# Layernorm, projection and the heads' first loads moved into the stages that count edges

**Profiler page.** The page is one execution under the profiler, slowest core; times in us unless marked ns, Lnnn a source line. Parts: engine busy times, 40 slices in busy tenths (PEclk is TensorE's granted clock), DMA queues, the critical chain, the costliest instruction groups (busy, mean ns, idle before and its releaser), DMA issues. The chain is left out here.

```text
span 3979.4 us, 69742 instructions
## 1 busy us (share of the span) xinstructions
PE 3475.2 (87%) x27387; PEld 2710.1 (68%) x27388; DVE 2905.3 (73%) x4461; ACT 2380.6 (60%) x3691; POOL 217.9 (5%) x212
## 2 busy tenths in 40 slices
PE   4999748888888898888865999789999999999799
PEld 2555435666666666666654899778887888888577
DVE  6999839999999999999955222366556565655485
ACT  3777628888888888888840011256655665444432
POOL 0000000000000000000001444200000000000010
PEclk9999969999999999999966999899999999999899
DMA  1222331111112311111136898432323322333210
GB/s 47 98 98 98 118 102 51 69 52 66 55 63 107 139 61 57 64 54 66 52 127 201 234 240 233 107 116 100 114 82 114 114 98 81 130 114 120 75 55 33
DMA packets 158629, 398.36 MB, mean 100 GB/s; under 512 B 26555, under 2 KB 104766, under 8 KB 140766
## 3 DMA queue, kind: packets, MB, share of 16 engines
q1 hardware_dynamic: 137592, 368.93, 26.6%
q0 software_dynamic: 13888, 20.07, 2.8%
q10 hardware_dynamic: 6822, 4.85, 0.4%
HBM read 328.61 MB, written 65.19 MB: 99 GB/s over the span
## 5 line engine op out<-in xcount | busy, mean ns | idle before, releaser
L932 PE MATMUL hd_psT<-ident,hd_scores 128*128 128x128 f32 (+1 forms) x5000 | 738.6, 286 | 31.9 <-ACT hd_scores L835 31.9
L844 ACT ACTIVATE hd_probsT<-hd_psT 128x768 f32<-128x768 f32 (+1 forms) x800 | 648.2, 835 | 188.9 <-PE hd_psT L932 187.9
L880 DVE SCALAR_TENSOR_TENSOR hd_scores<-hd_el,hx 128x3136 f32<-128x3136 f32 x200 | 695.7, 3478 | 24.3 <-DMA hd_mask<-mask_dram 18.3
L884 DVE CUSTOM_DVE_ANT_0 hd_scores<-hd_scores,hd_mask 128x3136 f32<-128x3136 f32 x200 | 684.1, 3421 | 8.6
L946 PE MATMUL hd_psO<-hd_probsT,hx 128*32 128x128 f32 (+1 forms) x10000 | 583.5, 286 | 100.5 <-ACT hd_probsT L844 99.7
L932 PEld LDWEIGHTS hd_psT<-ident,hd_scores 128*128 128x128 f32 (+1 forms) x5000 | 544.6, 143 | 185.8 <-issue 183.3
L835 ACT ACTIVATE hd_scores<-hd_scores,hd_negmax 128x1664 f32<-128x1664 f32 (+1 forms) x400 | 640.7, 1602 | 10.6 <-DVE hd_negmax L884 10.4
L1394 PE MATMUL ly_psO<-hx_a,ly_probsT 128*128 128x256 f32 x2500 | 583.6, 381 | 0.0
L1352 ACT ACTIVATE ly_probsT<-ly_psT 128x768 f32<-128x768 f32 (+1 forms) x300 | 249.3, 831 | 469.2 <-PE ly_psT L1383 469.1
L946 PEld LDWEIGHTS hd_psO<-hd_probsT,hx 128*32 128x32 f32 (+1 forms) x10000 | 322.9, 110 | 299.5 <-ACT hd_probsT L844 175.8
L1394 PEld LDWEIGHTS ly_psO<-hx_a,ly_probsT 128*128 128x128 f32 x2500 | 453.6, 189 | 71.3 <-issue 16.6
(11 more groups left out here) (309 smaller groups left out, 3695.7 us busy)
## 6 DMA issues: line engine op xcount, KB each, us to landing
ly_mask<-mask_dram SPq DMA_DIRECT2D x75, 1568.0 KB, 6.7
hd_mask<-mask_dram SPq DMA_DIRECT2D x50, 1568.0 KB, 7.0
moe_w<-in_L_ffn_w SPq DMA_DIRECT2D x144, 512.0 KB
mask_dram<-logc SPq DMA_DIRECT2D x200, 196.0 KB, 1.9
hd_el<-el_dram SPq DMA_DIRECT2D x5, 1568.0 KB, 10.0
hd_el<-el_slope_dram SPq DMA_DIRECT2D x4, 1568.0 KB, 12.9
hd_el<-el_dram ACTq DMA_DIRECT2D x3, 1568.0 KB, 18.4
y_dram<-hd_y_stage POOLq DMA_DIRECT2D x50, 64.0 KB, 6.1
```

Source lines behind the costliest of these rows:

```text
L844: nc.scalar.activation(pT[:, gi % 2, 0:w], psT[gi % 2][:, 0:w], ACT.Copy).then_inc(s_ev, 1)
L880: nc.vector.scalar_tensor_tensor(sc[:, c, :], el[:, h, 0, :], hx[:, b, o:o + 1], el[:, h, 1, :], ALU.subtract, ALU.min).then_inc(s_lk, 1)
L884: nc.vector.tensor_tensor_reduce(out=sc[:, c, :], in0=sc[:, c, :], in1=mask[:, B % 2, :], scale=1.0, scalar=3.0e38, op0=ALU.add, op1=ALU.m ...
L932: last = nc.tensor.transpose(psT[gi % 2][0:r, t * P:(t + 1) * P], sc[:, u % 3, c0:c0 + r], g["ident"][:, :])
```

**Old kernel.**

- median time: 3983.88 us
- time of the profiled execution: 3981.09 us
- its span: 3979.4 us
- granted TensorE clock, mean: 0.952
- PE busy: 3475.2 us (87%)
- DVE busy: 2905.3 us (73%)
- ACT busy: 2380.6 us (60%)
- POOL busy: 217.9 us (5%)
- DMA: 398.36 MB, mean 100 GB/s

**Task.**

```python
def _L0_gnn_ref(x, edge_index, W, a_left, a_right):
    N, H, C = 3125, 8, 32
    loops = jnp.arange(N)
    src = jnp.concatenate([edge_index[0], loops])
    dst = jnp.concatenate([edge_index[1], loops])
    Wh = (x @ W.T).reshape(N, H, C)
    e_left = jnp.einsum('nhc,hc->nh', Wh, a_left)
    e_right = jnp.einsum('nhc,hc->nh', Wh, a_right)
    e = e_left[src] + e_right[dst]
    e = jnp.where(e >= 0, e, 0.2 * e)
    e_max = segment_max(e, dst)
    e_exp = jnp.exp(e - e_max[dst])
    alpha = e_exp / (segment_sum(e_exp, dst)[dst] + 1e-16)
    return segment_sum(Wh[src] * alpha[:, :, None], dst).reshape(N, H * C)
...
x = x + _L0_gnn_ref(_layernorm(x), edge_index, W, a_left, a_right)
```

**Change tried.** The functions for the edge stage and for the first layernorm and projection become one. The node features and the weights are loaded on ScalarE's queue at the start. VectorE normalises three parts of five blocks before it looks for the windows, two after, and forms the codes after that. ScalarE takes over the copies of the turned edge list, the square roots, and the copies of the turned nodes and of their projections. In the counting stage GpSimd's queue loads the heads' first four rows, with their scaled copies, and the first two masks; the diagonal is patched in two parts, the first 1250 entries during the counting, the others in the heads' stage. Below is the core of the diff.

```diff
+def edges_nodes_phase(nc, g, src, dst, x_in, w, a_l, a_r, hx, spare):
...
+            def transpose_x(b):
+                pe.wait_ge(s_n, b + 1)
+                if b >= 2:
+                    pe.wait_ge(s_xc, b - 1)
+                for k in range(2):
+                    last = nc.tensor.transpose(psX[b % 2][:, k * P:(k + 1) * P], x[:, b, k * P:(k + 1) * P], g["ident"][:, :])
+                last.then_inc(s_xT, 1)
+
+            def project(b):
+                pe.wait_ge(s_xc, b + 1)
+                if b >= 2:
+                    pe.wait_ge(s_hc, b - 1)
+                for k in range(2):
+                    last = nc.tensor.matmul(psH[b % 2][:, 0:R], xT[:, b % 2, k, :], wx[:, k, :], start=k == 0, stop=k == 1)
+                last.then_inc(s_h, 1)
+            pe.wait_ge(s_wx, 6)
+            for b in range(NB):
+                transpose_x(b)
+                if b:
+                    project(b - 1)
+            project(NB - 1)
...
+        def _(act):
+            act.dma_start(wn[:, :, :], w.rearrange("(k p) n -> p k n", p=P)).then_inc(s_wn, 16)
...
+                act.dma_start(x[:, b:b + full_, :],
+                              x_in[b * P:(b + full_) * P, :].rearrange("(b p) f -> p b f", p=P)).then_inc(s_x[p], 16)
...
+            act.wait_ge(s_ci, 12)
+            for k, o in enumerate((srcT, dstT)):
+                for q in range(EC):
+                    n = k * EC + q
+                    r = min(P, ET - q * P)
+                    act.wait_ge(s_T, n + 1)
+                    nc.scalar.activation(o[:, q * P:q * P + r], psT[n % 2][:, 0:r], ACT.Copy).then_inc(s_Tc, 1)
+            for k in range(2):
+                act.wait_ge(s_wT, k + 1)
+                nc.scalar.activation(wT[:, k, :], psW[k][:, 0:D], ACT.Copy).then_inc(s_wTc, 1)
...
+            def copy_x(b):
+                act.wait_ge(s_xT, b + 1)
+                if b >= 2:
+                    act.wait_ge(s_h, b - 1)
+                nc.scalar.activation(xT[:, b % 2, :, :].rearrange("p k n -> p (k n)"), psX[b % 2][:, 0:2 * P],
+                                     ACT.Copy).then_inc(s_xc, 1)
+
+            def copy_h(b):
+                act.wait_ge(s_h, b + 1)
+                nc.scalar.activation(hx[:, b, :], psH[b % 2][:, 0:R], ACT.Copy).then_inc(s_hc, 1)
+            for p in range(NPART):
+                part = slice(p * PART, (p + 1) * PART)
+                act.wait_ge(s_mv, p + 1)
+                nc.scalar.activation(rs[:, 1, part], rs[:, 0, part], ACT.Sqrt).then_inc(s_sq, 1)
+                for b in range(p * PART, (p + 1) * PART):
+                    copy_x(b)
+                    if b:
+                        copy_h(b - 1)
+            copy_h(NB - 1)
...
+            def normalise(p):
+                part = slice(p * PART, (p + 1) * PART)
+                dve.wait_ge(s_x[p], 16 if p < NPART - 1 else 32)
+                for b in range(p * PART, (p + 1) * PART):
+                    cs(nc.vector.bn_stats(st[:, b, :], x[:, b, :]))
+                cs.wait()
+                for b in range(p * PART, (p + 1) * PART):
+                    cs(nc.vector.bn_aggr(mv[:, b, :], st[:, b, :]))
+                cs.wait()
+                nc.vector.tensor_scalar(rs[:, 0, part], mv[:, part, 1], 1e-5, None, ALU.add).then_inc(s_mv, 1)
+                dve.wait_ge(s_sq, p + 1)
+                nc.vector.reciprocal(rs[:, 1, part], rs[:, 1, part]).then_inc(s_rs, 1)
+                dve.wait_ge(s_rs, p + 1)
+                for b in range(p * PART, (p + 1) * PART):
+                    nc.vector.tensor_scalar(x[:, b, :], x[:, b, :], mv[:, b, 0:1], rs[:, 1, b:b + 1],
+                                            ALU.subtract, ALU.mult).then_inc(s_n, 1)
...
-            for k, o in enumerate((srcT, dstT)):
-                for q in range(EC):
-                    n = k * EC + q
-                    r = min(P, ET - q * P)
-                    dve.wait_ge(s_T, n + 1)
-                    nc.vector.tensor_copy(o[:, q * P:q * P + r], psT[n % 2][:, 0:r]).then_inc(s_Tc, 1)
-            dve.wait_ge(s_Tc, 2 * EC)
+            for p in range(NPART - 2):
+                normalise(p)
             dve.wait_ge(s_ci, 12)
-            code, cc = g["codes"][:, 0, :], g["codes"][:, 1, :]
-
-            c(nc.vector.tensor_scalar(code, dstT[:, :], float(SA), None, ALU.mult))
-            c.wait()
-            for a in range(1, SA):
-                c(nc.vector.scalar_tensor_tensor(code, srcT[:, :], float(a * SC), code, ALU.is_ge, ALU.add))
-                c.wait()
-
-            c(nc.vector.scalar_tensor_tensor(cc, dstT[:, :], float(-SA), code, ALU.mult, ALU.add))
-            c.wait()
-            c(nc.vector.scalar_tensor_tensor(cc, cc, float(-SC), srcT[:, :], ALU.mult, ALU.add))
             dve.wait_ge(s_mmb, 16)
...
+            for p in range(NPART - 2, NPART):
+                normalise(p)
+            dve.wait_ge(s_Tc, 2 * EC)
...
+            for h in range(HG):
+                for i, rows in enumerate((g["el_dram"], g["el_slope_dram"])):
+                    pool.dma_start(el[:, h, i, :], rows[h:h + 1, 0:NS].broadcast_to([P, NS])).then_inc(s_el, 16)
+            diag = diagonal(g, 0, LOOP_R[0], LOOP_Q)
+            loop = lambda i: lv[:, i, :].rearrange("p (q o) -> p q o", o=1)
+            for j in range(ROWS):
+                pool.wait_ge(s_out[j], 16 * LANDED + 16)
+            pool.dma_start(loop(0), diag, allow_slow_non_contiguous=True).then_inc(s_lin, 16)
+            pool.wait_ge(s_lexp, 1)
+            nc.gpsimd.tensor_scalar(lv[:, 2, :], lv[:, 1, :], 1.0, None, ALU.add).then_inc(s_lone, 1)
+            pool.wait_ge(s_lln, 1)
+            nc.gpsimd.tensor_scalar(lv[:, 3, :], lv[:, 2, :], -1.0, None, ALU.mult).then_inc(s_lneg, 1)
+            pool.wait_ge(s_lneg, 1)
+            pool.dma_start(diag, loop(3), allow_slow_non_contiguous=True).then_inc(s_lout, 16)
+            pool.wait_ge(s_lout, 16)
+            for b in range(2):
+                pool.dma_start(mask[:, b, :], g["mask_dram"][b * P:(b + 1) * P, :]).then_inc(s_first, 16)
+            pool.wait_ge(s_el, 16 * 2 * HG)
+            pool.wait_ge(s_first, 32)
...
+                if w == LOOP_AT:
+                    act.wait_ge(s_lin, 16)
+                    nc.scalar.activation(lv[:, 1, :], lv[:, 0, :], ACT.Exp, scale=-1.0).then_inc(s_lexp, 1)
+                if w == LOOP_AT + 1:
+                    act.wait_ge(s_lone, 1)
+                    nc.scalar.activation(lv[:, 2, :], lv[:, 2, :], ACT.Ln).then_inc(s_lln, 1)
...
-            load_el(sp, 0, 0, 0)
-            for B in range(BLOCKS):
-                if B >= 2:
-                    sp.wait_ge(s_nm, (B - 1) * HG)
+            for B in range(2, BLOCKS):
+                sp.wait_ge(s_nm, (B - 1) * HG)
                 b = B % NB
+                if B == L1_LOOPS // P:
+                    sp.wait_ge(s_lout, 16)
                 sp.dma_start(mask[:, B % 2, :], g["mask_dram"][b * P:(b + 1) * P, :]).then_inc(s_mask[B % 2], 16)
...
-            def slope_el(h):
-                act.wait_ge(s_el[h], 16)
-                nc.scalar.activation(el[:, h, 1, :], el[:, h, 0, :], ACT.Copy, scale=SLOPE).then_inc(s_sl, 1)
-            for h in range(1, HG):
-                load_el(act, 0, h, 0)
-            slope_el(0)
             exps(0, 0)
             exps(0, 1)
-            for h in range(1, HG):
-                slope_el(h)
             for u in range(UNITS):
+                if u == LOOP_UNIT:
+                    act.wait_ge(s_lin, 16)
+                    nc.scalar.activation(lv[:, 1, :], lv[:, 0, :], ACT.Exp, scale=-1.0).then_inc(s_lexp, 1)
+                if u == LOOP_UNIT + 1:
+                    act.wait_ge(s_lone, 1)
+                    nc.scalar.activation(lv[:, 2, :], lv[:, 2, :], ACT.Ln).then_inc(s_lln, 1)
...
-                node_phase(nc, g, "n0", xt, x_in=a["x"], add_loops=True)
-                project_phase(nc, g, "p0", xt, hx, a["L0_gnn_W"], a["L0_gnn_a_left"], a["L0_gnn_a_right"], HEADS, True)
-            heads_phase(nc, g, hx, y_dram)
+            sbh = lambda n, sh: s.enter_context(nc.sbuf_tensor(n, sh, F32))
+            hx = sbh("hx0", [P, NB, D + 2 * HEADS])
+            el = sbh("el_heads", [P, HG, 2, NS])
+            mask = sbh("mask_heads", [P, 2, NS])
...
+                edges_nodes_phase(nc, g, a["src"], a["dst"], a["x"], a["L0_gnn_W"], a["L0_gnn_a_left"], a["L0_gnn_a_right"],
+                                  hx, el)
+                adjacency_phase(nc, g, el, mask)
+            heads_phase(nc, g, hx, el, mask, y_dram)
```

More of the change, by code:

```diff
@@ L36 @@
 WQ, WPQ = 2, WIN // 2
+HG = P // CH
+PASSES = HEADS // HG
+FULL = N // P
+PART = 5
+NPART = NB // PART
+EXTRA = N - FULL * P
+assert NPART * PART == NB and EXTRA > 0
 def new_semaphore(nc, g, name):
@@ L102, in edges_phase @@
         tail = E - (E // P) * P
+        R = D + 2 * HEADS
+        NL = -(-HEADS * NB // P)
+        LR = HEADS * NB // NL
+        flat = spare[:, :, :, :].rearrange("p h i n -> p (h i n)")
```

(174 more changed lines are left out.)

130 lines of the change are left out of this document (5 added, 125 removed).

**After the run.** Change in run time: -1.8%.

The changed kernel takes 3910.25 us (median of 4 runs, 3903.64 to 3918.7), the kernel before 3981.77 us beside it (4 runs, 3974.78 to 3987.48). The ratio is 0.9824, with a 95% interval from 0.9805 to 0.9843.

What follows compares the result with a forecast made beforehand. The prediction took VectorE's two passes per unit to pace the heads' steady part, with stages in sequence before it. From 3984 us, less 107, plus 31 and 3, it forecast 3911 us, range 3885 to 3938.

Steps and rivals of the forecast that it cites:

- The gap between counting and heads: From the end of counting to the heads' second unit: about 7.5 us in place of 114.8, giving back 107 us.
- The longer edge stage: Edge stage, now carrying 25 blocks of layernorm and projection: ends at about 85 us, 31 later.
- What counting and heads pay: In counting and heads, ScalarE gets four more functions with table loads: 3 us allowed.
- The way to the slower side: Counting: 12.5 MB of rows and patched diagonal add 0.5 us to each of 200 windows, about 4011 us; slower 0.04.
- The sum: Whole kernel: 3984 - 107 + 31 + 3 = 3911 us.

**Why the prediction was right in its sum, and where a step missed.**

**The gap between counting and heads.** The forecast was that with layernorm, projection and first loads out of the way, only a barrier, a fold and one unit stay between the end of counting and the heads' second unit, and that this gives back 107 us. This is the main cause of the gain, and it measured 107.5: from ScalarE's last copy in the counting stage to the second unit's start 117.7 us lay before, 10.2 after. (Counted as the forecast did, from the first instruction behind the counting's barrier, it is 114.8 and 7.2.) With only the loads of rows and masks moved back into the heads' stage the gap was 30.0 us and the kernel took 3930.15 us, so of the 70 us some 19 come from the early loads, and some 51 from the rest of the change, above all from the two stages that stand alone no more.

**The longer edge stage.** The forecast was that it would end at about 85 us, 31 later, because ScalarE takes its work in order: a part's square root stands behind the copies of the part before. It ended 29.5 us later, at 83.11. The mechanism held: with the roots taken ahead of the copies, the stage after it began 11.5 us earlier, with no work removed. But two sizes in this step were off, in opposite directions. The parts of five blocks were put at 9 to 11 us each; between the roots of the first three parts 8.6 and 7.2 us passed (29.59, 38.15, 45.31), and 9.8 between those of the last two (59.21, 68.99), where TensorE came from an 8 us pause. And the forecast left out that 3.2 MB of node features and 0.26 MB of weights, loaded at the start, delay the edge list: its cast to f32, the first work on it, began at 16.34 us in place of 7.49. With these features loaded later, from GpSimd's queue, the cast began at 8.30 and the stage ended at 75.46. With the 8.85 us of this delay counted, the same reasoning would have put the end at about 94 us, 11 too late: that the step came within 2 us is luck.

**What counting and heads pay.** 3 us were allowed for four more functions of ScalarE with their table loads. This is the step that missed by its size: 6.5 us were lost in the counting stage, and none in the heads. Around the patch of the diagonal in the counting stage 2.9 us were lost: two table loads of 1.28 us each and a small function stand between ScalarE's copies, and the lag of VectorE's passes behind the kernel before grew from 33.1 to 36.04 us over these few windows. The patch itself is worth some 1.9 us, which it cost in three further kernels with the same patch; the other 1.0 came with TensorE's granted clock, which fell to 0.50 from 352.3 to 355.5 us in this execution and in none of theirs. The Trainium skill's page "ScalarE: Activation LUTs", in its section "What ACT_TABLE_LOAD costs", puts a load at about 1283 ns and a drain of about 1380 ns beside it. Here the load agrees, at 1.28 us, and the drain does not show: the load at 349.84 us began as the function before it ended, at 349.83, and the next function began 1.29 us after it. In the heads the same two functions vanished behind VectorE, whose units kept their 6.87 us: 71.49 us ahead before them and 71.50 after. Most of the rest was not in the forecast: the eight row loads, issued by GpSimd just as counting starts, made VectorE's first pass 3.1 us later than it was with the loads moved to the heads (8.78 us after the edge stage, 5.64 without). The last 0.5 us were lost by the fourth pass; 0.3 were lost there without the loads too, and their cause is open.

**The way to the slower side** was that the row loads (put at 12.5 MB, by the trace 12.85) and the patch would slow each of the 200 windows of the counting by 0.5 us. They did not: the rows had landed when 15 passes had begun, the lag to the kernel before grew by 0.5 us in all up to then, and from the sixth to the 121st window it stayed within 0.12 us.

**The sum** came to 3911 us and 3910.25 were measured. The terms by the trace are 107.5 less 29.5 less 6.5, or 71.5 in place of 73; the measured medians differ by 71.5. That the forecast lies within 1 us is partly luck: the kernel before was put at 3984 us and measured 3981.77 beside the changed one, the counting's loss was twice the allowance, and the runs of one kernel spread over 15 us.

**What to carry to other kernels.**

Look for stages that stand between two others and whose engines wait on one another for most of their time: here they could run beside a stage that waits as well, and the first transfers of the next stage under the one before, for 107.5 us less between two stages and 36.0 us more within them. When streams are merged on an engine that takes its work in order, look at what each short function stands behind: square roots of 0.2 us, each queued behind the copies of the part before, cost 11.5 us of the 29.5 that the merged stage grew by. What is loaded early should come behind what is needed first: here the edge list, 0.83 MB on SyncE's queue, came 8.85 us later beside 3.43 MB on ScalarE's.

**What the runs showed that was not expected.**

The row loads from GpSimd's queue delayed an engine that needed none of them: VectorE stood idle for 6.78 us ahead of its first pass of the counting stage and waited for nothing that the profile shows, and for 3.64 us, behind ScalarE, when the loads were moved to the heads' stage. With the loads kept, it was 7.13 us in the kernel that loads the node features later and 6.78 in the one with the square roots ahead of the copies.

TensorE's pace in the edge stage fell after a pause, by the windows view of the kernel after (window: us, busy us of PE, PEld, DVE, ACT, POOL, then granted clock, DMA share, GB/s):

```profile
52.00:60.00 8.00, 0.14 (x1) 0.00 (x0) 7.34 (x25) 0.61 (x2) 0.00 (x0) 0.70 0.03 0
60.00:69.00 9.00, 8.51 (x30) 6.40 (x30) 3.63 (x16) 3.60 (x11) 0.00 (x0) 0.70 0.00 0
```

Between 52 and 60 us TensorE had almost nothing to do, and in this stretch and the next the granted clock averages 0.70 of full speed, a mixture of its two levels of 1.2 and 2.4 GHz. The first two projections after the pause took about 2.0 us each, the third 1.28 and the later ones 1.08. By this trace the low level lasts from 55.2 to 65.4 us. In the kernel with the square roots ahead of the copies TensorE paused for 2.9 us there instead of 8.0, and the low level lasted 3.4 us, from 53.5 to 56.9. So the window search, by making TensorE pause, also seems to have made the part behind it slower; only these two lengths of pause speak for it.
